# Two joined attentions: score products in groups of four through four shared PSUM banks, bias rows folded, jobs moved to other units

## The chip, the cores and the metric

The program runs on one core of one Trainium2 chip. The time is device microseconds of one execution; for the kernel before there are three, with a median of 2390.02 us (2374.71 to 2392.70). The core's engines are named as in the profile: PE (TensorE, matrix products, with PEld for its weight loads), DVE (VectorE), ACT (ScalarE), POOL (GpSimd) and SP (SyncE, which here only issues transfers).

## The reference, cut to what matters

A two-layer decoder over x of 8 batches x 256 rows x 256 columns, with a context of the same size. Each layer is a self part, a cross part and a feed-forward part of 8 experts, of which each row takes 2; each part's result is added to x and a layer norm follows. Layer 0 has a convolution and a causal cross attention. In layer 1, where the change lies, both parts are attentions of 16 heads of 16 columns:

```python
# self, on x
scores = q @ k.T / sqrt(256); ctx = softmax(scores) @ v
x = layernorm(x + ctx)
# cross, q from the new x, k and v from the context
scores = (x Wq + bq) @ (c Wk + bk).T / 4
top, idx = top_k(scores, 32)              # 32 of 256 per row and head
ctx = softmax(top) @ gathered (c Wv + bv)
x = layernorm(x + ctx Wo + bo)
```

## The kernel before, in words

The program runs eight stages in turn: layer 0's convolution and cross attention, its router and experts, then `paired_attention` (both attentions of layer 1, woven together), then the router and experts of layer 1. The change edits `paired_attention` and the order of some weight loads.

The two attentions form a pipeline over the 8 batches. While the cross attention works on batch i, the self attention is at batch i+1 (the mirrored products, exponentials and normalisation) and at batch i+2 (projections and row maxima). One batch is 16 units. A unit is one half of the columns (m), one half of the query rows (qt) and one pair of heads (j, 0 to 3): 32 columns, so a product of 32 contracted rows and 512 results that fill one PSUM bank.

For each unit the cross attention does this. PE makes the scores (`c_score`), ACT copies them out (`copy_scores`). DVE takes the 32 largest in four rounds, each of a max8 and a match-replace for both heads (`select`). ACT takes the exponentials of all scores (`keep`) and of those left over after the selection (called drop here, function `drop`), POOL subtracts one from the other (`subtract`), so only the kept ones stay. PE turns the result (`c_turn`), ACT copies it (`turned`), and PE gathers the values (`c_gather`). The functions `select` and `drop` tie the engines: select of unit u+1 waits for drop of unit u-1, and drop of u waits for select of u.

The self attention makes each score block twice. `s_score` makes it with queries in rows, and DVE takes row maxima (`s_maximum`); `mirror` makes it with keys in rows and adds the negated maxima by a second product, and ACT takes the exponentials (`exponentials`). The maxima come across by `split_maxima` on POOL and `turn_maxima` on PE.

There are eight PSUM banks: two for self scores, two for cross scores, one for turned probabilities, two for gathered contexts, and one, `j_bank`, through which all projections, turns of x, token rows and output projections pass ("jobs"). Each job is a piece of work on PE and then a copy on ACT, and the next job may start only after that copy. Each engine has its own fixed instruction order, written out by hand in one function `body(i, later, following, third)`: which job stands in which unit is the `if u == ...` lists. Batch 0, 6 and 7 are written out, batches 1 to 5 are a loop. Ahead of them stands an opening: all of self batch 0, most of self batch 1 and the first cross queries and keys. In the loop, SP loads the context of the next batch; at the stage's start it loads all eight experts' second weights, at its end six of the first, and the router stage loads the last two of the first.

## Time and profile before

| | |
|---|---|
| median of three runs | 2390.02 us |
| profiled execution, its own time | 2385.86 us |
| its span, first to last instruction | 2384.1 us |
| busy: PE / DVE / ACT / POOL | 1941.4 / 1390.0 / 812.4 / 667.6 us |
| mean granted clock of TensorE | 0.761 of 2.4 GHz |
| the joined attentions | about 818 to 1942 us; their units from 951.7 to 1918 |

The page gives busy time per engine and the span in 40 slices of 59.6 us. In the timeline, a number in square brackets is how long the engine sat idle before the row and which instruction's end released it. A granted clock of 0.50 means 1.2 GHz and 1.00 means 2.4 GHz. An fp32 product appears in the trace as two instructions.

### The profile page before, as it was taken

What the parts mean: (1) busy time and instruction counts of PE and PEld (TensorE: products, weight loads), DVE (VectorE), ACT (ScalarE), POOL (GpSimd) and SP (SyncE); (2) the same over time, 40 slices, a digit from 0 to 9 for tenths busy, and PEclk for the clock granted to TensorE, in tenths of its full rate; (3) what the DMA queues carried; (4) which work ended last, traced back from release to release, by engine and by line L of the source; (5) the groups of instructions that cost most, each with busy time, mean ns of one, the idle gap of its engine ahead of it and who ended that gap; (6) DMA issues with size and microseconds to landing.
All of it is one profiled execution on the core that took longest, in us unless ns stands there. A gap on an engine that the chain in (4) does not pass through costs nothing. (4 is left out here: it accounts for less than half of the span.)

```text
span 2384.1 us, 37855 instructions
## 1 busy us (share of the span) xinstructions
PE 1941.4 (81%) x9332; PEld 1165.6 (49%) x9333; DVE 1390.0 (58%) x4508; ACT 812.4 (34%) x1709; POOL 667.6 (28%) x895
## 2 busy tenths in 40 slices
PE   5979997599998166989898888988887655999990
PEld 4855555367666123444444444444433343676760
DVE  3544443544443412888878879697989924444445
ACT  1224442011111021655555555555555521111110
POOL 2321110122322102242425252424343410333321
PEclk9999997699999556565656665566665557999995
DMA  8300002000000430000000000000002031111103
GB/s 276 99 10 10 9 9 107 31 33 32 32 33 29 151 100 0 5 1 6 1 5 0 5 0 5 0 1 4 0 6 107 1 115 58 33 33 33 33 29 108
DMA packets 57858, 92.52 MB, mean 39 GB/s; under 512 B 5968, under 2 KB 47760, under 8 KB 57232
## 3 DMA queue, kind: packets, MB, share of 16 engines
q1 hardware_dynamic: 36592, 57.50, 6.9%
q0 software_dynamic: 7488, 20.46, 2.7%
q10 hardware_dynamic: 13664, 13.38, 1.9%
q14 instruction: 84, 0.69, 0.1%
q8 instruction: 30, 0.49, 0.1%
HBM read 74.81 MB, written 16.52 MB: 38 GB/s over the span
## 5 line engine op out<-in xcount | busy, mean ns | idle before, releaser
L1230 POOL TENSOR_TENSOR c_prob<-c_kept,c_prob 128x512 f32<-128x512 f32 x128 | 162.5, 1269 | 588.3 <-ACT c_prob L1716 588.3
L1844 DVE MATCH_REPLACE8 w_up<-c_top,w_up 128x256 f32<-128x256 f32 x768 | 308.3, 409 | 0.7 <-issue 0.4
L2265 PE MATMUL e_u<-w_up,e_xgT 128*128 x624 | 286.1, 602 | 1.9 <-DVE e_xgT L2325 1.4
L1840 DVE MAX8 c_top<-w_up 128x8 f32<-128x256 f32 x768 | 285.7, 413 | 0.8 <-DVE c_top L1840 0.2
L2286 PE MATMUL e_yb<-w_down,e_hidT 128*128 x1248 | 282.5, 380 | 1.1 <-DVE e_hidT L2333 1.1
L2315 ACT ACTIVATE e_hid<-e_raw 128x512 f32<-128x512 f32 x156 | 98.3, 630 | 529.8 <-DVE e_raw L2345 529.8
L2286 PEld LDWEIGHTS e_yb<-w_down,e_hidT 128*128 128x128 f32 x1248 | 231.6, 190 | 30.3 <-issue 2.5
L1416 PE MATMUL c_s<-c_kz,c_qT 32*128 32x512 f32 x256 | 222.2, 962 | 13.7 <-ACT c_kz L1639 12.2
L1426 PE MATMUL c_t<-ident,c_prob 128*128 128x128 f32 x512 | 131.9, 407 | 92.8 <-POOL c_prob L1230 92.6
L1426 PEld LDWEIGHTS c_t<-ident,c_prob 128*128 128x128 f32 x512 | 84.3, 202 | 229.3 <-POOL c_prob L1230 175.6
L2345 DVE TENSOR_TENSOR e_raw<-e_u,r_bias_up 128x512 f32<-128x512 f32 x156 | 107.9, 692 | 147.7 <-PE e_u L2265 147.7
L2265 PEld LDWEIGHTS e_u<-w_up,e_xgT 128*128 128x128 f32 x624 | 114.5, 194 | 117.9 <-issue 117.9
L2353 DVE TENSOR_TENSOR e_y<-e_yb,e_bias_down 128x256 f32<-128x256 f32 x78 | 33.2, 425 | 215.9 <-PE e_yb L2286 215.9
L1824 DVE TENSOR_REDUCE s_neg_max<-s_b 128x2 f32<-128x512 f32 x128 | 82.0, 683 | 128.3 <-PE s_b L1347 128.3
L1347 PE MATMUL s_b<-w_up 32*128 32x512 f32 x256 | 125.7, 968 | 35.3 <-DVE s_neg_max L1824 32.1
L2229 POOL DMA_INDIRECT ys<-e_y,e_place x78 | 77.8, 998 | 240.9 <-DVE e_y L2353 240.9
L1840 DVE MAX8 c_top<-c_scores 128x8 f32<-128x256 f32 x256 | 95.6, 415 | 67.8 <-ACT c_scores L1699 67.7
L2219 POOL DMA_INDIRECT e_xg<-x_rows,e_index x78 | 77.5, 994 | 201.4 <-PE e_x L2254 196.9
L1368 PE MATMUL s_b<-w_up 32*128 32x512 f32 x256 | 121.9, 987 | 7.9 <-ACT w_up L1666 7.1
L1716 ACT ACTIVATE c_prob<-w_up,c_neg_max 128x256 f32<-128x256 f32 x256 | 115.6, 505 | 24.9 <-DVE w_up L1844 24.9
L1708 ACT ACTIVATE c_kept<-c_scores,c_neg_max 128x256 f32<-128x256 f32 x256 | 116.1, 500 | 4.5
L1723 ACT ACTIVATE w_up<-c_t 128x512 f32<-128x512 f32 x128 | 76.4, 597 | 88.6 <-PE c_t L1426 88.1
(309 smaller groups left out, 3175.6 us busy)
## 6 DMA issues: line engine op xcount, KB each, us to landing
w_up<-in_L_up SPq DMA_DIRECT2D x16, 1024.0 KB, 13.6
w_down<-in_L_down SPq DMA_DIRECT2D x16, 1024.0 KB, 12.0
r_bias_up<-in_L_b_up SPq DMA_DIRECT2D x2, 4096.0 KB, 18.3
k_rows<-ys ACTq DMA_DIRECT2D x32, 256.0 KB, 2.9
c_cT<-in_ctxT SPq DMA_DIRECT2D x16, 256.0 KB, 2.7
x_rows<-x_all SPq DMA_DIRECT2D x2, 2048.0 KB, 8.3
x_all<-in_x ACTq DMA_DIRECT2D x1, 2048.0 KB, 13.7
e_bias_down<-in_L_b_down SPq DMA_DIRECT2D x2, 1024.0 KB, 4.3
```

The costliest lines, as they stand in the source:

```text
L1230: nc.gpsimd.tensor_tensor(prob[:, u % 2, :, :], kept[:, u % 2, :, :], prob[:, u % 2, :, :], ALU.subtract).then_inc(c_p_ready, 1)
L1347: nc.tensor.matmul(fold(s_banks[j % 2][:, :], 2), s_both[rows, m, 0, qt * P:(qt + 1) * P], s_alone[rows, m, :, 1, :], start=True, stop=Tru ...
L1368: nc.tensor.matmul(fold(s_banks[j % 2][:, :], 2), s_both[rows, m, 1, kt * P:(kt + 1) * P], s_alone[rows, m, :, 0, :], start=True, stop=False)
L1416: nc.tensor.matmul(fold(c_banks[u % 2][:, :], 2), qT[rows, m, qt * P:(qt + 1) * P], kz[rows, m, :, :], start=True, stop=True).then_inc(c_s ...
L1426: last = nc.tensor.transpose(t_bank[:, c:c + P], prob[:, u % 2, h, kt * P:(kt + 1) * P], g.ident[:, :])
L1708: last = nc.scalar.activation(kept[:, u % 2, h, :], scores[:, u % 2, h, :], ACT.Exp, bias=c_neg_max[:, u % 2, h:h + 1])
L1716: last = nc.scalar.activation(prob[:, u % 2, h, :], rest[:, u % 2, 1, h, :], ACT.Exp, bias=c_neg_max[:, u % 2, h:h + 1])
L1840: nc.vector.max(top8[:, u % 2, h, r, :], src[h]).then_inc(top_step, 1)
L1844: last = nc.vector.match_replace(rest[:, u % 2, r % 2, h, :], top8[:, u % 2, h, r, :], src[h], NEG)
L2265: last = nc.tensor.matmul(up_bank[c][:, :], xgT[:, k, :], g.w_up[:, bass.ds(at, 512)], start=k == 0, stop=k == KC - 1)
L2286: last = nc.tensor.matmul(y_bank[:, 0:D], hidT[:, n, :], g.w_down[:, bass.ds(at, D)], start=n == 0, stop=n == UC - 1)
L2345: nc.vector.tensor_tensor(raw[:, c * 512:(c + 1) * 512], up_bank[c][:, :], r.bias_up[:, bass.ds(e * U + c * 512, 512)], ALU.add)\
```

## The change

- The two self and two cross score banks become four banks that all three families of score products share. `s_score`, `mirror` and `c_score` now make four products, one for each pair of heads, each in its own bank and behind its own wait for that bank; before, the self products came in twos and the cross products singly.
- `copy_scores` copies four units' scores at a time, into a buffer of 8 units that lies in the place of the last two experts' second weights (6 and 7). These two are loaded in the router stage instead.
- The value bias is taken through the output projection once, in the opening, and added to the output bias (`turn_bias`, `project_bias`). The one-row products that added bias rows in `c_v` and `tail` go; POOL adds the one summed bias to each batch instead.
- `match_replace` writes in place, so the left-over scores have one buffer for each unit parity.
- Jobs move: values to unit 1, cross queries and keys of the second half to unit 2, self queries and keys of the next batch to units 6 and 12 (they were in 8 and 11), self maxima on DVE to units 8, 9, 12 and 13 (they were in 9 to 15), self norm moments to unit 9.

```diff
+                                            ALU.add).then_inc(c_added, STEP)
+                    pool.wait_ge(c_added, i + STEP)
+                    nc.gpsimd.tensor_tensor(c_norm.y[:, :, :], c_norm.y[:, :, :], spread(bias[:, :], QT, 1),
                                             ALU.add).then_inc(c_norm.summed, STEP)
...
-                def s_score(i, m, d):
-                    qt = d // 2
-                    n = d % 2 * 2
+                def s_score(i, m, qt, free, count):
                     pe.wait_ge(s_qk_ready, i + (m + 1) * HALF)
-                    if m == 0 and d == 0:
-                        wait_reuse(pe, s_exp_ready, i)
-                    else:
-                        pe.wait_ge(s_max_ready, i + m * HALF + d * 2)
-                    for j in (n, n + 1):
+                    for j in range(PAIRS):
                         rows = slice(32 * j, 32 * j + 32)
-                        nc.tensor.matmul(fold(s_banks[j % 2][:, :], 2), s_both[rows, m, 0, qt * P:(qt + 1) * P],
+                        if free is not None:
+                            pe.wait_ge(free, count + j + 1)
+                        nc.tensor.matmul(fold(banks[j][:, :], 2), s_both[rows, m, 0, qt * P:(qt + 1) * P],
                                          s_alone[rows, m, :, 1, :], start=True, stop=True).then_inc(s_s_ps, 1)
...
+                def mirror(i, m, kt, free, count):
...
-                def c_score(i, u):
-                    m, qt, j = unit(u)
-                    if u % HALF == 0:
-                        pe.wait_ge(c_qk_ready, i + (m + 1) * HALF)
-                    wait_reuse(pe, c_s_read, i + u - 1)
-                    rows = slice(32 * j, 32 * j + 32)
-                    nc.tensor.matmul(fold(c_banks[u % 2][:, :], 2), qT[rows, m, qt * P:(qt + 1) * P],
-                                     kz[rows, m, :, :], start=True, stop=True).then_inc(c_s_ps, 1)
+                def c_score(i, m, qt, free, count):
+                    pe.wait_ge(c_qk_ready, i + (m + 1) * HALF)
+                    for j in range(PAIRS):
+                        rows = slice(32 * j, 32 * j + 32)
+                        pe.wait_ge(free, count + j + 1)
+                        nc.tensor.matmul(fold(banks[j][:, :], 2), qT[rows, m, qt * P:(qt + 1) * P],
+                                         kz[rows, m, :, :], start=True, stop=True).then_inc(c_s_ps, 1)
...
+                    pe.wait_ge(bvT_ready, 1)
+                    for k in range(KC):
+                        last = nc.tensor.matmul(j_bank[:, 0:D], bvT[:, k, :], wc.wo[:, k * D:(k + 1) * D],
+                                                start=k == 0, stop=k == KC - 1)
...
-                        if u + 1 < UNITS:
-                            c_score(i, u + 1)
-                        elif following:
-                            c_score(n, 0)
...
-                            if u in (4, 8):
-                                s_gather(n, u // 4 - 1)
-                            if u < 8:
-                                mirror(n, u // 4, u % 4)
-                        if third and u >= 9:
-                            s_score(n + STEP, (u - 9) // 4, (u - 9) % 4)
+                            if u == 0:
+                                mirror(n, 0, 0, c_s_read, i)
+                            if u == 1:
+                                mirror(n, 0, 1, s_exp_ready, n)
+                            if u == 4:
+                                s_gather(n, 0)
+                                mirror(n, 1, 0, c_s_read, i + PAIRS)
+                            if u == 5:
+                                mirror(n, 1, 1, s_exp_ready, n + HALF)
+                            if u == 7:
+                                s_gather(n, 1)
...
+                            if u == 5:
+                                mirror(n, 1, 1, s_exp_ready, n + HALF)
+                            if u == 7:
+                                s_gather(n, 1)
                         if u:
                             c_turn(i, u - 1)
                         elif later:
                             c_turn(i - STEP, UNITS - 1)
-                        if third and u == 15:
-                            s_score(n + STEP, 1, 3)
-                        if u == 0:
+                        if u == 1:
+                            if not following:
+                                pe.wait_ge(c_qk_ready, i + HALF)
+                            c_v(i)
+                        if u == 2:
+                            pe.wait_ge(c_v_ready, i + STEP)
+                            c_qk(i, 1)
                             if following:
-                                pe.wait_ge(maxT_ready, n + HALF)
-                            c_qk(i, 1)
-                        if u == 2:
+                                c_score(i, 0, 1, s_exp_ready, n + PAIRS)
+                            else:
+                                c_score(i, 0, 1, c_s_read, i)
+                        if u == 3:
                             pe.wait_ge(c_qk_ready, i + STEP)
-                            c_v(i)
-                        if u == 3:
-                            pe.wait_ge(c_v_ready, i + STEP)
                             if following:
                                 turn_maxima(n, 1)
                         if u == 4 and later:
-                            if following:
-                                pe.wait_ge(maxT_ready, n + STEP)
                             c_turn_raw(i - STEP, 1)
                         if u == 5:
                             if later:
                                 turn_context(i - STEP)
+                                pe.wait_ge(c_ctxT_ready, i)
                             if third:
-                                if later:
-                                    pe.wait_ge(c_ctxT_ready, i)
                                 s_turn_x(n + STEP)
-                        if u == 6 and following:
+                        if u == 6:
                             if third:
                                 pe.wait_ge(s_xT_ready, n + 2 * STEP)
-                            elif later:
-                                pe.wait_ge(c_ctxT_ready, i)
-                            s_turn_raw(n, 0)
-                        if u == 7 and later:
                             if following:
+                                s_turn_raw(n, 0)
                                 pe.wait_ge(s_token_ready, n + HALF)
-                            tail(i - STEP)
+                            if third:
+                                s_qk(n + STEP, 0)
+                            if following:
+                                c_score(i, 1, 0, s_exp_ready, n + HALF + PAIRS)
+                            else:
+                                c_score(i, 1, 0, c_s_read, i + PAIRS)
+                        if u == 7:
+                            if third:
+                                pe.wait_ge(s_qk_ready, n + STEP + HALF)
+                            if later:
+                                tail(i - STEP)
                         if u == 8:
                             if later:
                                 pe.wait_ge(c_y_ready, i)
-                            else:
-                                pe.wait_ge(s_token_ready, n + HALF)
+                            if following:
+                                s_turn_raw(n, 1)
                             if third:
-                                s_qk(n + STEP, 0)
-                        if u == 9 and following:
-                            if third:
-                                pe.wait_ge(s_qk_ready, n + STEP + HALF)
-                            s_turn_raw(n, 1)
+                                s_score(n + STEP, 0, 0, c_s_read, i + HALF)
+                        if u == 9 and third:
+                            s_score(n + STEP, 0, 1, s_max_ready, n + STEP)
                         if u == 10:
                             if following:
                                 pe.wait_ge(s_token_ready, n + STEP)
                             if third:
                                 s_v(n + STEP)
+                                c_score(i, 1, 1, s_max_ready, n + STEP + PAIRS)
+                            else:
+                                c_score(i, 1, 1, c_s_read, i + HALF)
...
+                        if u == 12:
+                            if following:
+                                c_turn_x(n)
+                                pe.wait_ge(c_xT_ready, n + STEP)
                             if third:
                                 s_qk(n + STEP, 1)
-                        if u == 13 and following:
+                                s_score(n + STEP, 1, 0, c_s_read, i + HALF + PAIRS)
+                        if u == 13:
                             if third:
-                                pe.wait_ge(s_qk_ready, n + 2 * STEP)
-                            c_turn_x(n)
-                        if u == 14 and following:
-                            c_qk(n, 0)
+                                s_score(n + STEP, 1, 1, s_max_ready, n + STEP + HALF)
+                            if following:
+                                c_qk(n, 0)
+                        if u == 14:
+                            if third:
+                                c_score(n, 0, 0, s_max_ready, n + STEP + HALF + PAIRS)
+                            elif following:
+                                c_score(n, 0, 0, c_s_read, i + HALF + PAIRS)
...
-                def copy_scores(i, u):
-                    act.wait_ge(c_s_ps, i + u + 1)
-                    wait_reuse(act, topk_ready, i + u - 1)
-                    wait_reuse(act, c_kept_ready, i + u - 1)
-                    nc.scalar.activation(scores[:, u % 2, :, :], fold(c_banks[u % 2][:, :], 2), ACT.Copy)\
-                        .then_inc(c_s_read, 1)
+                def copy_scores(i, k):
+                    for u in range(k * PAIRS, (k + 1) * PAIRS):
+                        act.wait_ge(c_s_ps, i + u + 1)
+                        wait_reuse(act, topk_ready, i + u + 1 - HALF)
+                        wait_reuse(act, c_kept_ready, i + u + 1 - HALF)
+                        nc.scalar.activation(scores[:, u % HALF, :, :], fold(banks[u % PAIRS][:, :], 2), ACT.Copy)\
+                            .then_inc(c_s_read, 1)
...
-                        if u + 1 < UNITS:
-                            copy_scores(i, u + 1)
-                        elif following:
+                        if u in (3, 7, 11):
+                            copy_scores(i, u // PAIRS + 1)
+                        if u == 15 and following:
...
-                            last = nc.vector.match_replace(rest[:, u % 2, r % 2, h, :],
-                                                           top8[:, u % 2, h, r, :], src[h], NEG)
+                            last = nc.vector.match_replace(rest[:, u % 2, h, :], top8[:, u % 2, h, r, :], src[h], NEG)
...
+                s_maximum(STEP, 1, 0)
+                dve.wait_ge(bias_ps, 1)
+                nc.vector.tensor_tensor(bias[:, :], j_bank[:, 0:D], wc.bo[:, :], ALU.add).then_inc(bias_ready, 1)
...
                         select(i, u)
                         if u == 8 and later:
                             c_norm.vector_moments(nc, dve, i - STEP)
-                        if u == 10 and following:
+                        if u == 9 and following:
                             s_norm.vector_moments(nc, dve, i + STEP)
-                        if u >= 9 and third:
-                            s_maximum(i + 2 * STEP, (u - 9) // 4, (u - 9) % 4)
-                        if u == 15 and third:
-                            s_maximum(i + 2 * STEP, 1, 3)
+                        if u in (8, 9, 12, 13) and third:
+                            s_maximum(i + 2 * STEP, (u - 8) // PAIRS, u % PAIRS)
...
-                    g.load_down(sp, a["L1_down"], range(E))
+                    g.load_down(sp, a["L1_down"], range(6))
...
+            g.load_down(sp, a["L1_down"], range(6, E))
...
```

The order of instructions on PE, at three places. First the opening, from the end of the first self queries/keys of batch 0's second half (`s_b` are the score banks, `s_pieces` the maxima on their way, `s_maxT` the turned maxima, `s_o` the gathered contexts). Before:

```order
376 L1347 MATMUL s_b<-w_up 128x512 x8
377 L1354 MATMUL s_j<-ident,s_pieces 128x128 x4
378 L1368 MATMUL s_b<-w_up 128x512 x2
379 L1373 MATMUL s_b<-s_maxT,ones 128x512 x2
380 L1368 MATMUL s_b<-w_up 128x512 x2
381 L1373 MATMUL s_b<-s_maxT,ones 128x512 x2
```

Now:

```order
376 L1347 MATMUL s_b<-w_up 128x512 x8
377 L1354 MATMUL s_j<-ident,s_pieces 128x128 x4
378 L1363 MATMUL s_b<-w_up 128x512 x4
379 L1368 MATMUL s_b<-s_maxT,ones 128x512 x4
380 L1363 MATMUL s_b<-w_up 128x512 x4
```

The mirrored products and the products that add the maxima to them now alternate in fours.

Second, PE in units 6 to 8 of batch 0 (`c_t` is the turned probabilities, `c_s` the cross scores, `c_o` and `s_o` the gathers, `s_j` with a 128x256 product a projection, with `ident` a turn). Before:

```order
450 L1397 MATMUL s_j<-ident,w_up 128x128 x4
451 L1416 MATMUL c_s<-c_kz,c_qT 128x512
452 L1442 MATMUL c_o<-w_up,c_val 32x128 x8
453 L1368 MATMUL s_b<-w_up 128x512 x2
454 L1373 MATMUL s_b<-s_maxT,ones 128x512 x2
455 L1426 MATMUL c_t<-ident,c_prob 128x128 x4
456 L1416 MATMUL c_s<-c_kz,c_qT 128x512
457 L1385 MATMUL s_o<-w_up 32x256 x16
458 L1426 MATMUL c_t<-ident,c_prob 128x128 x4
459 L1304 MATMUL s_j<-w_up 128x256 x2
460 L1307 MATMUL s_j<-w_up 128x256 x2
```

Now:

```order
430 L1392 MATMUL s_j<-ident,w_up 128x128 x4
431 L1310 MATMUL s_j<-w_up 128x256 x2
432 L1313 MATMUL s_j<-w_up 128x256 x2
433 L1410 MATMUL s_b<-c_kz,c_qT 128x512 x4
434 L1436 MATMUL c_o<-w_up,c_val 32x128 x8
435 L1380 MATMUL s_o<-w_up 32x256 x16
436 L1420 MATMUL c_t<-ident,c_prob 128x128 x8
```

The self queries and keys (128x256) stand before the turn of unit 6 now, and behind that of unit 7 before.

Third, PE in units 11 to 13 of batch 0. Before:

```order
474 L1397 MATMUL s_j<-ident,c_raw 128x128 x4
475 L1304 MATMUL s_j<-w_up 128x256 x2
476 L1307 MATMUL s_j<-w_up 128x256 x2
477 L1416 MATMUL c_s<-c_kz,c_qT 128x512
478 L1347 MATMUL s_b<-w_up 128x512 x2
479 L1426 MATMUL c_t<-ident,c_prob 128x128 x4
```

Now:

```order
447 L1392 MATMUL s_j<-ident,c_raw 128x128 x4
448 L1420 MATMUL c_t<-ident,c_prob 128x128 x4
449 L1295 MATMUL s_j<-ident,c_xb 128x128 x4
450 L1310 MATMUL s_j<-w_up 128x256 x2
451 L1313 MATMUL s_j<-w_up 128x256 x2
452 L1347 MATMUL s_b<-w_up 128x512 x4
```

The second half's self queries and keys now stand behind the turn of unit 11 and the turn of the cross x, and the first four products that need them follow at once.

## Rows read from the trace of the kernel before

**Rows 1.** The page, span in 40 slices: DVE busy and clock, tenths.

```profile
DVE  3544443544443412888878879697989924444445
...
PEclk9999997699999556565656665566665557999995
```

**Rows 2.** Windows of the stage: us, busy of PE, PEld, DVE, ACT, POOL, clock, DMA.

```profile
1310.00:1430.00 120.00, 102.39 (x439) 51.51 (x439) 98.08 (x383) 66.15 (x149) 42.96 (x40) 0.63 0.01 3
...
1790.00:1930.00 140.00, 90.65 (x370) 46.20 (x370) 123.50 (x512) 71.63 (x164) 51.63 (x43) 0.55 0.12 46
```

**Rows 3.** Groups by line, 900 to 2000: busy us, mean ns, idle before.

```profile
L1840 DVE MAX8 c_top<-c_scores 128x8 f32<-128x256 f32 x256 | 95.6, 415 | 67.8 <-ACT c_scores L1699 67.7
```

**Rows 4.** Timeline of DVE: start, us, row, idle before in brackets.

```profile
1330.49 0.76 DVE L1840 MAX8 c_top<-c_scores 128x8 f32<-128x256 f32 x2 [2.02 <-ACT c_scores L1699]
...
1379.01 0.75 DVE L1840 MAX8 c_top<-c_scores 128x8 f32<-128x256 f32 x2 [4.46 <-ACT c_scores L1699]
1397.65 0.75 DVE L133 BATCH_NORM_STATS2 c_stats<-c_y 128x6 f32<-128x256 f32 x2 [6.80 <-POOL c_y L1220]
1414.55 0.75 DVE L133 BATCH_NORM_STATS2 s_stats<-s_y 128x6 f32<-128x256 f32 x2 [2.79 <-POOL s_y L1215]
1454.06 1.29 DVE L1824 TENSOR_REDUCE s_neg_max<-s_b 128x2 f32<-128x512 f32 x2 [2.16 <-PE s_b L1347]
1457.40 0.75 DVE L1840 MAX8 c_top<-c_scores 128x8 f32<-128x256 f32 x2 [2.05 <-ACT c_scores L1699]
...
1905.05 0.74 DVE L1840 MAX8 c_top<-c_scores 128x8 f32<-128x256 f32 x2
1910.82 0.74 DVE L1840 MAX8 c_top<-c_scores 128x8 f32<-128x256 f32 x2
```

**Rows 5.** Timeline of ACT, POOL and PE in unit 5 of that batch.

```profile
1367.11 0.93 ACT L1716 ACTIVATE c_prob<-w_up,c_neg_max 128x256 f32<-128x256 f32 x2
1368.12 1.26 POOL L1230 TENSOR_TENSOR c_prob<-c_kept,c_prob 128x512 f32<-128x512 f32 x1 [6.93 <-ACT c_prob L1716]
...
1373.13 1.12 PE L1289 MATMUL s_j<-ident,c_ctx 128*128 128x128 f32 x4 [2.66 <-POOL c_ctx L1200]
...
1376.80 0.89 ACT L1716 ACTIVATE c_prob<-w_up,c_neg_max 128x256 f32<-128x256 f32 x2
```

**Rows 6.** Timeline: products (two rows at 1376.14 together), jobs, and their copies.

```profile
1336.33 1.01 ACT L1639 ACTIVATE c_kz<-s_j,c_bk_masked,pair_mask 128x256 f32<-128x256 f32 x2
...
1376.14 1.21 PE L1416 MATMUL c_s<-c_kz,c_qT 32*128 32x512 f32 x1
1376.14 1.22 PE L1368 MATMUL s_b<-w_up 32*128 32x512 f32 x2
...
1384.00 2.08 PE L1368 MATMUL s_b<-w_up 32*128 32x512 f32 x4
...
1397.92 1.03 PE L1304 MATMUL s_j<-w_up 128*128 128x256 f32 x4
...
1399.85 0.60 ACT L1628 ACTIVATE w_up<-s_j 128x512 f32<-128x512 f32 x1 [0.64 <-PE s_j L1307]
1400.35 1.26 ACT L1630 ACTIVATE w_up<-s_j,pair_mask 128x512 f32<-128x512 f32 x2
...
1410.40 3.62 PE L1323 MATMUL s_j<-w_up 128*128 128x256 f32 x8
```

**Rows 7.** Timeline of the opening: a round of maxima, a round of exponentials.

```profile
857.80 2.08 PE L1347 MATMUL s_b<-w_up 32*128 32x512 f32 x4 [1.44 <-DVE s_neg_max L1824]
...
870.94 1.09 ACT L1666 ACTIVATE w_up<-s_b 128x512 f32<-128x512 f32 x2 [2.59 <-PE s_b L1373]
```

**Rows 8.** Windows, columns as in Rows 2.

```profile
1390.00:1394.00 4.00, 4.00 (x9) 1.68 (x8) 0.84 (x5) 0.36 (x1) 0.00 (x0) 0.50 0.00 0
1398.00:1402.00 4.00, 3.78 (x29) 2.23 (x30) 3.83 (x17) 3.23 (x7) 0.00 (x0) 1.00 0.00 0
```

**Rows 9.** Transfers issued from 1900 on: KB each, us to landing.

```profile
w_up<-in_L_up SPq DMA_DIRECT2D x2, 1024.0 KB, 18.8
```

208 lines of the change are left out of this document (107 added, 101 removed).

## The prediction

> **What bounds the kernel now.** I read the page first: its slices show VectorE (DVE) at 9 in few of the slices 16 to 32 and TensorE (PE) at a granted clock of 5 to 6 tenths there, while the feed-forward parts run at 9 [rows 1]. Only that stage, the joined attentions of layer 1, is edited. The second view, busy time by stretch, shows no engine full in it: in 120 us PE is busy 102.4 and DVE 98.1 [rows 2]. Third, the groups by line: DVE idled 67.7 us for score copies [rows 3]. Fourth, DVE's timeline over one batch of the loop, from 1330.49 to 1457.40, 126.9 us: seven waits of over a microsecond, three for score copies in units 5 to 7 (7.05 together, the largest, 4.46, shown), then 6.80, 2.79, 2.16 and 2.05, together 20.9 [rows 4]. The other 106 us are DVE's own work, and a unit of the selection takes it 5.77 us (1905.05 to 1910.82). So DVE is the engine to feed, and the waits say who feeds it late. Fifth, all engines in one unit [rows 5]: the second exponentials of a unit (line 1716, "drop") at 1367.11, POOL's difference, a turn on PE, a job in the one shared bank j, its copy on ScalarE (ACT), and the next drop at 1376.80, 9.7 us later. DVE may not start unit u+1 before drop u-1: several links over 5.77 in a row make it wait.
>
> **The sum.** It is made against the profiled 2385.86 us (span 2384.1); the median shown, 2390.02, is 4.2 more, and the differences are added to the median.
>
> *Products four at a time.* Each product is two instructions. At 1.2 GHz two products in two row groups take 2.08 us for both halves (1384.00); at 1376.14 three ran together, and each one's first half took 1.2 us, no longer than alone [rows 6]. Bounds for four: 2.1, or 4.2 if pairs run in turn; the nearest row is the triple, so 2.1. Per batch the 16 single products become 4 groups and the other two families halve, some 45 us less PE. PE isn't what DVE waits for by itself, so I price this only where it stands in a chain. The Trainium skill, "TensorEngine Tiling (Array Packing)", Tiling Modes and Theoretical Speedup, has four tiles of 32 rows working independently, up to 4x.
>
> *The opening, before the loop.* A block of eight self maxima is four rounds of 2.08 (PE) [rows 7], 1.29 (DVE) [rows 4] and hand-overs, 3.5 us each, 14.0. With four banks the last product ends at 2.1+2.4+0.1+2.1 = 6.8 and the last maximum at 7.5. A mirrored block is four rounds of 3.68 (2.59 of waiting and 1.09 of exponentials) [rows 7], 14.7; with four banks two rounds of 2.1+0.64+2.3+0.1, 10.2. First block: the projection queued behind its products starts 4.3 sooner; second block 6.5; mirrored blocks 4.5 twice, and 2 where the first group overlaps the maxima. Batch 1's opening part is 910.3 to 951.7, 41.4. New: products 6.8, projection 3.8, its copies 2.0, then at once the scores of the second half (today they stand behind a turn of x and the cross projection), 17.7 when the bias sum is added; turn 1.1, copy 0.7, projection 3.8, copies 1.5, product 2.1, copy 0.6 and hand-overs: 27.9, saved 13.5. Together 35. The bias steps (two transposes, two products, a copy, an add) stand in it, and PE was at full clock for part of 901 to 914: I take **-28** (bounds -10, if pairs run in turn, and -35).
>
> *The loop, five batches.* A link with PE job J and copy a is 1.4 (POOL), 1.2 (c_turn), J, 0.15, a, 0.9: 3.65+J+a. J is 3.6 us at 1.2 GHz (1410.40) and 1.9 at 2.4 (twice 1.03, overlapping, from 1397.92); a is 0.6 for a job of one copy, 1.5 for cross queries/keys (0.5 and 1.01), 1.9 for self ones (0.60 and 1.26) [rows 6]. Walked from a batch's start, cold / warm:
> unit 0: keep 1.2, exponentials, copy, drop behind DVE: 6.8/6.8.
> unit 1: gather 1.1 and mirror 2.75 before c_turn 1.2, values 3.6, copy, drop: 9.3/6.3.
> unit 2: cross queries/keys, 3.65+3.6+1.5: 8.75/6.6.
> unit 3: ACT alone, four copies 2.4, keep 1.2, two copies, drop: 5.8/5.8.
> unit 4: gather 3.6 and mirror hold PE till 3.4, exponentials till 5.8, three copies 1.8, drop: 8.6/6.3.
> unit 5: unchanged, 9.8/8.8 (9.7 now).
> unit 6: token turn and copy 1.9, self queries/keys, moved here from unit 8: 3.65+1.9+3.6+1.9 = 11.05/8.45.
> unit 7: product 2.1, gathers 1.1 and 3.6 before c_turn, tail 3.6, copy, drop: 10.2/6.4.
> Then 4.2 for the difference and two adds until the cross sum stands, which DVE takes behind unit 8: at 74.5 or 59.7, where today it stands at 67.2 (1397.65-1330.49). Score copies ahead of time save little here: the copy that DVE waits for comes 1.1 us behind a drop that it needs anyway. Behind that, the self moments no longer wait (-2.8), nor the last maxima and first scores (-4.2). But DVE now has its maxima (1,0) behind unit 12, and their products come only after drop 11, the turn of x and its copy, the self queries/keys and their copies, and the product: 12.25 cold, 8.65 warm, plus 1.0 of the drop, against 5.77 of work: a new wait of 7.5 or 3.9.
> Which clock? The mean is 0.63 now [rows 2]. It is 1.00 behind a dense gather, and 0.50 in the tail with its one-row bias products, though PE is busy 4.00 of 4.00 us [rows 8]. Those rows go, and groups of four fill the array; but PE pauses oftener. So a mix: links of 8, 8.4, 5.8, 6.6, 9.6, 10.7 and 6.8 behind the 6.8, 62.7, give 66.9 for the sum, and 59.0 behind it (52 of work, a wait of 7) against 59.7. That is 126 against 126.9 to 129. I take -1.6 each, **-8** (bounds -45, all warm, and +45, all cold).
>
> *Other batches.* Batch 0 has no tail: **-3**. Batch 6 has no unit-12 job: **0** (-5 to +5). The last hardly waits today, and the extra add makes its sum later: **+3**. After it two bias products less (1.2 each) and one add more (1.3): **-1**.
>
> *At nothing:* the replacement in place (same instruction, same waits), cT released earlier, and two w_down loads moved behind the routing's: 2 MB more, where the last 2 MB landed in 18.8 us (issued at 1951), and the experts begin at 2004 [rows 9]. Without that cover they would cost 5 us.
>
> Sum: -28-8-3+0+3-1 = -37: **2353 us**, -1.6%. About 1% is what a measurement of this kernel can tell from no change.
>
> **Rivals.**
> *Warm loop, 0.22.* Denser groups and no bias rows hold the clock at 2.4 GHz. For it: the 1.00 of [rows 8]. Against: in unit 5 PE still idles 2.66 us for POOL [rows 5] and is cold there. -28-45-1-3: 2313. Its floor, DVE never waiting, is 12 less again in each of five batches: about 2253.
> *Cold loop, 0.22.* PE has less to do and pauses oftener, so it stays at 1.2 GHz, as from 1790 on, where the clock is 0.55 and only cross work is left at the end [rows 2]. +45-28: 2407 at the worst, half of it 2385, no change. The Trainium skill, "TensorE: Matmul & The Clock Gate", Part 1, has the low clock as the default that activity lifts; by that, less PE work is slower PE work, and the time 2385 to 2407. The cold end of the stage agrees.
> *Slower, 0.12.* Four row groups don't run as one. Then mirrors in units 1 and 4 cost 2.75 more, products in units 7 and 12 2.1: +9.7 in each of five batches and +14 in the other two, opening -10: 2390+48-8+14-10 = 2434. It decides once a group of four takes over 3.2 us. For it: no row shows four at once, and in the loop each product has its own wait and register step in front. Against: three at once cost nothing.
> *It doesn't do what it says, 0.04:* groups arrive late, DVE still waits for score copies; no change.
>
> **Numbers.** The forecast has 0.40. Faster by over 1% (under 2366): most of it and the warm case, 0.56. Within 1%: the cold case and edges of the forecast, 0.29. Slower by over 1% (over 2414): 0.15. The range for 8 in 10 is 2285 to 2408: the warm case is in without its floor, the cold case in, the slow rival out.
>
> **What would show it.** Right: four products in about 2.1 us; the opening 28 us shorter; in a batch no wait for score copies but one of 6 to 8 us for the cross sum at unit 8, and a new one of 4 to 8 us for s_b products behind unit 12; PE busy some 65 of 120 us. Wrong: no wait behind unit 12; batches under 118 or over 132 us; a clock over 0.75 or at 0.50 throughout; groups of four over 3 us.

## The result, and the profile after

The changed kernel takes 2288.31 us (median of four runs, 2288.00 to 2291.07) against 2391.18 (2374.71 to 2392.70) for the kernel before: a ratio of 0.959, 95% interval 0.955 to 0.963. The forecast was 2353 us, range 2285 to 2408. The sign was right, the size was not: -4.1% where -1.6% was forecast. The profiled execution's span is 2286.2 us, 97.9 less than before.

The page of the kernel after, its span in 40 slices (here of 57.2 us); it answers to [rows 1]:

```profile
PE   5979997499999447656555555655645356999990
...
DVE  2544444444444443988888979798999814444435
...
PEclk9999999599999757767677777786856577999995
```

From slice 17 to slice 30 PE is mostly busy 5 to 6 tenths where it was 8 to 9, and its granted clock is mostly 7 where it was 5 or 6. DVE is still the engine to feed.

Windows of one whole batch of the loop, first before, then after (columns as in [rows 2]):

```profile
1330.50:1457.40 126.90, 110.21 (x472) 55.21 (x468) 104.95 (x409) 69.83 (x156) 48.02 (x49) 0.62 0.01 3
```

```profile
1267.00:1388.00 121.00, 68.57 (x460) 40.67 (x459) 104.36 (x409) 68.59 (x156) 49.28 (x49) 0.74 0.01 3
```

PE is busy 69 of 121 us where it was 110 of 127, and the clock is 0.74 where it was 0.62; DVE's own work, 104.4 us, is what it was (105.0). (The 120 us of [rows 2] are not a whole batch.)

DVE's timeline, after: the first selection, then every wait of over a microsecond in the batch that starts at 1266.87; it answers to [rows 4]:

```profile
906.56 0.75 DVE L1870 MAX8 c_top<-w_down 128x8 f32<-128x256 f32 x2 [4.54 <-ACT w_down L1727]
...
1266.87 0.75 DVE L1870 MAX8 c_top<-w_down 128x8 f32<-128x256 f32 x2 [2.75 <-issue]
1318.13 0.75 DVE L1870 MAX8 c_top<-w_down 128x8 f32<-128x256 f32 x2 [4.24 <-ACT w_down L1727]
1326.76 0.75 DVE L133 BATCH_NORM_STATS2 c_stats<-c_y 128x6 f32<-128x256 f32 x2 [2.77 <-POOL c_y L1224]
1362.99 2.49 DVE L1855 TENSOR_REDUCE s_neg_max<-s_b 128x2 f32<-128x512 f32 x4 [6.04 <-PE s_b L1347]
1387.92 0.75 DVE L1870 MAX8 c_top<-w_down 128x8 f32<-128x256 f32 x2 [2.72 <-issue]
```

(The score copies now lie in the place of the weights `w_down`.) In units 0 to 7 of this batch DVE has no wait of over a microsecond. What is left is the first score copy of unit 8, the cross sum behind it, the self products behind unit 12, and 2.7 us at the turn from one batch to the next, for which no engine is named.

The 98 us, read off the starts of the batches' first selections in both traces:

| stretch | before | after | difference | forecast |
|---|---|---|---|---|
| first selection of the stage at | 951.7 | 906.6 | -45.1 | -28 |
| batch 0 | 118.8 | 116.3 | -2.5 | -3 |
| batches 1 to 5, each | 128.2 | 120.9 | -7.3 (x5: -36.2) | -1.6 (x5: -8) |
| batch 6 | 108.9 | 97.9 | -10.9 | 0 |
| batch 7, to its cross sum | 118.6 | 114.8 | -3.7 | +2 |
| all behind it | 445.4 | 446.0 | +0.6 | 0 |

By the last line the two weight loads that were priced at nothing cost nothing that can be seen: all behind the stage's last sum took 0.6 us more.

### The profile page after: what moved, and what is told of

The parts are those of the page before. It is cut to its first block and busy times, and to the rows that moved or that the text cites. A ratio compares the mean times of both kernels' runs of the same rounds, so it can differ in the third digit from the quotient of the medians.

```text
span 2286.2 us, 37790 instructions
## 1 busy us (share of the span) xinstructions
PE 1602.2 (70%) x9274; PEld 1056.0 (46%) x9275; DVE 1385.5 (61%) x4509; ACT 804.2 (35%) x1710; POOL 677.8 (30%) x903
## 5 line engine op out<-in xcount | busy, mean ns | idle before, releaser
L1420 PE MATMUL c_t<-ident,c_prob 128*128 128x128 f32 x512 | 116.0, 367 | 327.6 <-POOL c_prob L1234 321.4
L1234 POOL TENSOR_TENSOR c_prob<-w_up,c_prob 128x512 f32<-128x512 f32 x128 | 162.3, 1268 | 526.9 <-ACT c_prob L1744 526.6
L1420 PEld LDWEIGHTS c_t<-ident,c_prob 128*128 128x128 f32 x512 | 74.8, 183 | 394.0 <-POOL c_prob L1234 325.4
L1744 ACT ACTIVATE c_prob<-w_up,c_neg_max 128x256 f32<-128x256 f32 x256 | 115.8, 503 | 97.9 <-DVE w_up L1874 97.8
L1736 ACT ACTIVATE w_up<-w_down,c_neg_max 128x256 f32<-128x256 f32 x256 | 116.1, 500 | 4.6
L1870 DVE MAX8 c_top<-w_down 128x8 f32<-128x256 f32 x256 | 95.2, 413 | 37.0 <-ACT w_down L1727 26.4
L948 DVE TENSOR_REDUCE c_neg_max<-c_b 128x2 f32<-128x256 f32 (+1 forms) x128 | 63.7, 552 | 67.1 <-PE c_b L739 66.0
L1874 DVE MATCH_REPLACE8 w_up<-c_top,w_down 128x256 f32<-128x256 f32 x256 | 102.9, 408 | 0.7 <-issue 0.2
L2363 DVE COPY e_hidT<-e_t 128x512 f32<-128x512 f32 x156 | 100.6, 686 | 4.2 <-PE e_t L2305 1.0
## 6 DMA issues: line engine op xcount, KB each, us to landing
x_all<-in_x ACTq DMA_DIRECT2D x1, 2048.0 KB, 13.5
```

The source lines that it names most:

```text
L1234: nc.gpsimd.tensor_tensor(prob[:, u % 2, :, :], kept[:, u % 2, :, :], prob[:, u % 2, :, :], ALU.subtract).then_inc(c_p_ready, 1)
L1420: last = nc.tensor.transpose(t_bank[:, c:c + P], prob[:, u % 2, h, kt * P:(kt + 1) * P], g.ident[:, :])
L1736: last = nc.scalar.activation(kept[:, u % 2, h, :], scores[:, u % HALF, h, :], ACT.Exp, bias=c_neg_max[:, u % 2, h:h + 1])
L1744: last = nc.scalar.activation(prob[:, u % 2, h, :], rest[:, u % 2, h, :], ACT.Exp, bias=c_neg_max[:, u % 2, h:h + 1])
L1870: nc.vector.max(top8[:, u % 2, h, r, :], src[h]).then_inc(top_step, 1)
L1874: last = nc.vector.match_replace(rest[:, u % 2, h, :], top8[:, u % 2, h, r, :], src[h], NEG)
```

## The experiments

Eleven kernels, each timed in turn with the kernel before. A "loop batch" is the mean of batches 1 to 5, "first" the start of the first selection in the profiled execution.

| kernel | median us | ratio to before | loop batch | first |
|---|---|---|---|---|
| before | 2391 (2379 to 2385 beside the experiments) | 1 | 128.2 | 951.7 |
| after | 2288.3 | 0.959 (0.955 to 0.963) | 120.9 | 906.6 |
| x1 after, old concurrency | 2473.7 | 1.039 (1.035 to 1.043) | 143.4 | 920.1 |
| x2 after, bias rows back | 2311.9 | 0.972 (0.968 to 0.975) | 123.4 | 908.5 |
| x3 before, no bias rows | 2303.7 | 0.968 (0.965 to 0.972) | 116.3 | 953.0 |
| x6 before, bias at full height | 2308.1 | 0.969 (0.965 to 0.972) | 116.9 | 953.1 |
| v1 after, maxima later | 2271.7 | 0.955 (0.951 to 0.958) | 118.2 | 907.2 |
| v3 v1 and two job moves | 2271.1 | 0.953 (0.950 to 0.957) | 118.8 | 911.1 |
| x4 after, one job put back | 2311.6 | 0.966 (0.962 to 0.971) | 125.6 | 909.7 |
| x5 after, filler turns | 2290.2 | 0.959 (0.955 to 0.963) | 120.8 | 906.7 |
| x7 after, batches written out | 2280.3 | 0.957 (0.954 to 0.961) | 118.6 | 911.8 |
| v6 old loop, new opening, folded bias | 2265.3 | 0.951 (0.948 to 0.955) | 115.9 | 907.1 |
| v8 v6 and three steps | 2245.0 | 0.939 (0.935 to 0.943) | 112.6 | 914.5 |

**x1: are the four products side by side what pays?** The groups stay, but in a group the third self product waits for the second, and each cross product for the one before; the mirrored ones go pair by pair with their added maxima.

```diff
                         if free is not None:
                             pe.wait_ge(free, count + j + 1)
+                        if j == 2:
+                            pe.wait_ge(s_s_ps, i + m * HALF + qt * PAIRS + 2)
...
                         pe.wait_ge(free, count + j + 1)
+                        if j:
+                            pe.wait_ge(c_s_ps, i + m * HALF + qt * PAIRS + j)
```

> The changed kernel (2288 us), but with the old concurrency: self products run two by two and cross products one by one, each behind the end of the one before; places, jobs and buffers stay. Theory A (products of four side by side lift the granted clock, 0.50 to 0.82 in the opening from 834 to 850, and shorten what stands ahead of the turns): the clock in the loop falls from 0.75 to about 0.65, a batch of the loop from 121.6 us to about 127, the opening grows by 20, in all 2340 to 2360 us. Rival B (the score copies ahead of time and the moved jobs made the gain, the products were never on the path): 2288 to 2305 us, also with a lower clock.

Measured 2473.7 us, 185 over the changed kernel and 83 to 95 over the one before. B is out. A had the direction, and its own numbers too small: a batch of 143.4, not 127. x1 is not the order of before: there the cross products stood one to a unit, here four in a row stand in one place. A cross group, from PE's timeline of x1:

```profile
1370.18 8.45 PE L1418 MATMUL s_b<-c_kz,c_qT 32*128 32x512 f32 x8
```

Four products as a block of 8.45 us stand ahead of a turn, where the old order spread them over four units: a group is only good side by side. The same groups in the changed kernel, cold and warm:

```profile
1272.37 2.09 PE L1363 MATMUL s_b<-w_up 32*128 32x512 f32 x8
1285.09 1.14 PE L1410 MATMUL s_b<-c_kz,c_qT 32*128 32x512 f32 x8
```

And the clock. A stretch of the opening, first before, then after, then x1:

```profile
834.00:850.00 16.00, 10.51 (x24) 4.12 (x24) 5.16 (x8) 1.66 (x4) 1.22 (x5) 0.60 1.10 348
```

```profile
834.00:850.00 16.00, 12.36 (x50) 6.25 (x52) 10.11 (x18) 2.88 (x5) 1.46 (x6) 0.82 0.83 264
```

```profile
834.00:850.00 16.00, 13.91 (x32) 6.67 (x33) 5.06 (x8) 2.35 (x4) 1.22 (x5) 0.50 0.92 292
```

x1 keeps PE busiest of the three, 13.91 of 16 us, and is granted 0.50, the 1.2 GHz level throughout; the changed kernel is busy less and is granted 0.82. The three windows hold different stretches of the opening, so they compare clocks and not the same products; over the whole opening, from 818 us to the first selection, the clock is 0.56 before, 0.70 after and 0.63 in x1. A batch of x1's loop:

```profile
1202.00:1344.00 142.00, 113.11 (x452) 53.64 (x454) 104.55 (x407) 69.19 (x154) 49.30 (x49) 0.62 0.01 2
```

The clock is 0.62 at 113 of 142 us busy, in the changed kernel 0.74 at 69 of 121. How much of x1's 22.5 us a batch is the products' own time and how much the clock isn't separated. In the opening x1 still starts its first selection at 920.1: of the 45 us some 32 are what x1 keeps (the four banks and the new order of the opening), 13.5 the products side by side and the clock with them.

**x2 and x3: the bias rows, at both ends.** x2 puts the one-row products back into the changed kernel and drops the second POOL add; x3 takes them out of the kernel before, and leaves the value and output biases out.

```diff
-                                                    wc.wv[:, k * D:(k + 1) * D], start=k == 0, stop=k == KC - 1)
+                                             wc.wv[:, k * D:(k + 1) * D], start=k == 0, stop=False)
+                        last = nc.tensor.matmul(j_bank[:, t * D:(t + 1) * D], g.ones_row[:, :], wc.bv[0:1, :],
+                                                start=False, stop=True)
```

> The changed kernel with the one-row bias products back in the values and in the output projection, and without the second POOL add of each batch. Theory A: these are 4 products of about 1.2 us each in a batch, behind links with slack at unit 1, and on the way to the cross sum at unit 8, where the POOL add of 1.27 us falls away: 2288 plus 0 to 10 us, clock in the loop at least 0.72. Rival C (the one-row products are what held the clock down before): the clock in the loop falls below 0.68 and the time goes over 2310 us.

> The kernel before, with the one-row bias products of the joined attentions left out (their biases are not added). Theory A: the clock of the loop stays near 0.62, and the time falls by at most 15 us, to 2375 to 2391. Rival C (one-row products hold the clock down): clock over 0.68 in the loop and below 2360 us.

x2: 2311.9, 24 more, as rival C has it, but with the clock of the loop still at 0.72 to 0.74, as theory A has it: neither holds whole. Its one-row products ran at full clock, two in 0.69 us:

```profile
1285.61 0.69 PE L1335 MATMUL s_j<-c_bv,ones_row 1*128 1x256 f32 x2
```

x3: 2303.7, 75 less, far beyond theory A's 15; the clock of the loop is 0.68. So in the old order the bias rows alone were worth 12 us a batch, more than all that the whole change gave there. PE in the values job, kernel before:

```profile
1345.52 1.92 PE L1330 MATMUL s_j<-c_wv,c_cT 128*128 128x256 f32 x4
1347.37 1.22 PE L1332 MATMUL s_j<-c_bv,ones_row 1*128 1x256 f32 x2
...
1350.52 1.22 PE L1332 MATMUL s_j<-c_bv,ones_row 1*128 1x256 f32 x2
```

The job lasts 6.2 us, and 3.62 without the two rows in x3. The same happens in the output projection: 5.2 us of each batch directly, if both links are waited for in full. The other 7 or so of the 12 comes behind them, by difference. The ten microseconds behind the values job, kernel before, then x3:

```profile
1350.00:1360.00 10.00, 10.00 (x38) 4.13 (x36) 9.59 (x41) 5.91 (x13) 1.34 (x2) 0.50 0.11 26
```

```profile
1317.00:1327.00 10.00, 10.00 (x99) 4.92 (x100) 10.00 (x42) 9.19 (x23) 2.55 (x2) 1.00 0.11 26
```

PE is busy all of the time in both, at 1.2 GHz with the rows and at 2.4 without, and gets 99 instructions done instead of 38.

The four kernels together, as the mean batch of the loop:

| us | one-row products in | out |
|---|---|---|
| old order | 128.2 (before) | 116.3 (x3) |
| new order | 123.4 (x2) | 120.9 (after) |

(v6, the old order with the bias folded, has 115.9.) The two parts don't add. With the rows in, the new order gains 4.8; without them it loses 4.6. The rows cost 11.9 in the old order and 2.5 in the new, where they run at full clock. So of this change's 7.3 us a batch 4.8 came with the new order and 2.5 with the rows, though the rows alone would have given more than both.

**x6: the rows' time, or the clock?** The bias products stay in the kernel before, but contract 128 rows.

```diff
-                        last = nc.tensor.matmul(j_bank[:, t * D:(t + 1) * D], g.ones_row[:, :], wc.bv[0:1, :],
+                        last = nc.tensor.matmul(j_bank[:, t * D:(t + 1) * D], g.ident[:, :], wc.bv[:, :],
```

> The kernel before, each one-row bias product replaced by a product of the same 256 columns with 128 contracted rows (the identity against the bias spread over all rows), so that the result and the count of instructions stay. The kernel before without these products took 2304 us against 2379, its loop batch 116 us against 128. Theory D (the time of the products themselves, about 5 us of each batch in two links that DVE waits for): 2365 to 2391 us, no change from before. Rival E (one contracted row of 128 is what lets the granted clock fall; the clock was 0.50 from 1350 to 1360 behind them and 1.00 in the same place without them): the clock of the loop rises from 0.62 to 0.68, and 2310 to 2345 us.

2308.1 us, within 5 of leaving them out and 2 under E's range. E holds and D is out: the products are as many as before and the gain is there. PE's timeline of x6 in the values job:

```profile
1313.59 1.06 PE L1332 MATMUL s_j<-c_bv,ident 128*128 128x256 f32 x2
...
1316.11 0.60 PE L1332 MATMUL s_j<-c_bv,ident 128*128 128x256 f32 x2
```

And the window of x6 from there on:

```profile
1316.00:1326.00 10.00, 10.00 (x84) 4.79 (x84) 10.00 (x43) 8.47 (x20) 2.55 (x2) 1.00 0.08 26
```

The second of them runs in 0.60 us: the clock has risen inside the job, where with one-row products it stayed at 1.2 GHz. In the old order this is shown; what about the one row does it (the height itself, or the change of height from product to product) the runs don't tell apart, and x2 shows that the rows need not hold the clock.

**v1 and v3: the new wait behind unit 12.** v1 sets the second half's maxima behind selections 13 and 14, and their products and the first cross scores a unit later. v3 adds two moves in units 5 to 7.

```diff
-                        if u in (8, 9, 12, 13) and third:
-                            s_maximum(i + 2 * STEP, (u - 8) // PAIRS, u % PAIRS)
+                        if u in (8, 9, 13, 14) and third:
+                            s_maximum(i + 2 * STEP, (u - 8) // PAIRS, u % PAIRS - u // 13)
```

> The changed kernel with one move: the self maxima of the second half stand behind the selections of units 13 and 14 instead of 12 and 13, the second group of their products in unit 14, the next batch's first cross scores in unit 15. If the wait of 6 to 7 us behind unit 12 is a pure loss (the products come at 1362.99 where the selection of unit 12 ended at 1356.9, and selection 13 could run in between), a batch with third self work loses 6 us of it: six batches, 2288 - 36 = 2252 us. Rival: the first cross scores then come too late and the wait returns at the next batch's first selection, which waits 2.7 us already: 2280 to 2295 us.

> The changed kernel with three moves: the self maxima of the second half one unit later (2272 us alone); in unit 5 the turn of the self x ahead of the turn of the cross context, while POOL still normalises; the self queries and keys of the first half behind the output projection in unit 7 instead of ahead of it in unit 6. If the waits at unit 8 (5.0 for the score copy behind the sixth exponentials, 2.8 for the cross sum) hang on the links of units 5 and 6, they shrink by 5 us a batch: about 2245 us. Rival: the link of unit 7 becomes the long one, and the first self scores come late for their maxima behind unit 8: 2265 to 2275 us.

v1: 2271.7 us, 17 less, half of what was expected; a batch of 118.2. The wait is smaller and somewhere else, as DVE's timeline of v1 shows in the batch from 1256.58 on:

```profile
1365.05 2.48 DVE L1853 TENSOR_REDUCE s_neg_max<-s_b 128x2 f32<-128x512 f32 x4 [2.96 <-PE s_b L1347]
```

The second block of maxima waits 3.0 now instead of the first 6.0; the wait for the score copy of unit 8 is 5.0 (4.2 before the move), the one for the cross sum still 2.8. v3 is no better than v1: the wait at unit 8 went, and the one for the cross sum grew from 2.8 to 6.9. The time is the one that v3's rival gave, 2265 to 2275.

**x4: one job put back** (the self queries and keys of the first half from unit 6 to unit 8).

```diff
+                                pe.wait_ge(s_token_ready, n + STEP)
+                                s_qk(n + STEP, 0)
                                 s_score(n + STEP, 0, 0, c_s_read, i + HALF)
```

> The changed kernel with one job put back: the self queries and keys of the first half of the batch after next stand in unit 8 again (behind the turn of the self rows), not in unit 6. If the 10.5 us link of unit 6 (10.45 between the sixth and seventh exponentials) is what makes the score copy of unit 8 late, the wait of 4.2 there goes and the cross sum comes 5.5 us sooner; but the first self maxima then come later behind unit 8 and take most of it back: 2275 to 2290 us. If job places do not matter for the loop's first half: 2285 to 2291 us.

2311.6 us, 23 more, and neither expectation: the wait at unit 8 fell to 0.9, but the cross sum is waited for 5.7 us and the self products behind it 4.6, and the clock of the batch fell to 0.68. With groups of four, the place of this job is worth 4.7 us a batch.

**x5: fill PE's idle time.**

```diff
+                    for c in range(4):
+                        nc.tensor.transpose(t_bank[:, c * P:(c + 1) * P], g.ident[:, :], g.ident[:, :])
                     pe.wait_ge(c_p_ready, i + u + 1)
```

> The changed kernel with four idle turns (128 x 128, identity by identity, results overwritten) ahead of each turn of probabilities, while PE waits for POOL there. If idle time of TensorE is what lets the granted clock fall in units 5, 6 and 12 (0.58 to 0.74 there), the clock of the loop rises from 0.75 to over 0.85 and the links with jobs shorten by 1 to 3 us each: 2265 to 2280 us. Rival: the filler (1.1 us at the low clock, 0.66 at the high one) stands in the links itself where PE is late, or the clock does not rise: 2290 to 2310 us.

2290.2 us, no change; PE is busy 77 us of a batch, not 69, and the clock is 0.76, not the 0.85 that was hoped for. Filler of this size buys nothing here.

**x7: the wait with no name at the batch's start.** In the loop only; batches 0 and 6 end without it.

```diff
-            body(0, False, True, True)
-            with engine.Fori(STEP, (B - 3) * STEP + 1, STEP) as i:
-                body(i, True, True, True)
-            body(last_base - STEP, True, True, False)
-            body(last_base, True, False, False)
+            for b in range(B):
+                body(b * STEP, b > 0, b < B - 1, b < B - 2)
```

> The changed kernel with batches 1 to 5 of the joined attentions written out on the five engines instead of looped. In the loop DVE idles 2.6 to 2.75 us at each of the four turns from one iteration to the next, with nothing to wait for in the profile, and not at the step from batch 0 or to batch 6. If the turn of the loop costs this: 4 x 2.7 = 11 us less, 2277 us. Rival (a late score copy hides behind it, or written-out instructions are fetched more slowly): 2288 us or more.

2280.3 us, 8 less. The waits at the batches' starts are gone and batches 1 to 5 take 118.6, together 11.6 less, as forecast; 5 us of it go to the opening, whose first selection comes at 911.8. Why that is later stays open. The Trainium skill, "Runtime: NRT & Kernel Launch", Instruction fetch mechanics, has a taken branch to a far target stall until its page of instructions is fetched; the runs agree in that the loop's turn costs 2.7 us and the written-out one nothing, but no record here shows the fetch.

**v6 and v8: put together what paid.** v6 is the kernel before with the folded bias and with the opening in fours, over both pairs of banks:

```diff
+        obanks = s_banks + c_banks
...
-                for d in range(4):
-                    s_score(0, 0, d)
+                s_score4(0, 0, 0, None, 0)
+                s_score4(0, 0, 1, s_max_ready, 0)
```

> The kernel before with two parts of the change alone: the bias folded once (POOL adds it), and the opening in groups of four over the four score banks; the loop keeps two self and two cross banks, single cross products and all its old job places. If the gain of 98 us is the opening (45) and the bias rows (75 alone), less 5 us in each batch of the loop for the moved jobs: 2304 - 45 + 7 batches x 1.3 for the POOL add = 2268 us, and a batch of 117 us. Rival (groups of four are worth something in the loop too, and the old loop loses it): 2290 us or more.

2265.3 us, 23 faster than the changed kernel, at 2268 expected. The opening and the bias rows together give more than the whole change, and with the rows gone the new order of the loop costs 5 us a batch against the old one: 120.9 to 115.9. DVE's waits in a batch of v6, 1248.87 to 1364.87:

```profile
1307.60 0.75 DVE L133 BATCH_NORM_STATS2 c_stats<-c_y 128x6 f32<-128x256 f32 x2 [5.69 <-POOL c_y L1226]
1361.60 1.29 DVE L1880 TENSOR_REDUCE s_neg_max<-s_b 128x2 f32<-128x512 f32 x2 [2.16 <-PE s_b L1352]
```

With 1.98 at the batch's turn these are 9.8 us; the changed kernel has 15.8 (4.24, 2.77, 6.04 and 2.72). The difference stands at unit 8, 7.0 against 5.7, and above all in the wait for self products, 6.0 behind unit 12 against 2.2 near the batch's end. Which of its parts (groups, shared banks, moved jobs) costs most was not taken apart. v8 writes v6's batches out, swaps the two turns of unit 5, and lets POOL add bias and x ahead of time:

```diff
+                def c_shift(i):
+                    pool.wait_ge(c_ct_ps, i + STEP)
+                    nc.gpsimd.tensor_tensor(c_ctx[:, :, :], fold(batch_of(g.x_all, i), QT), spread(bias[:, :], QT, 1),
+                                            ALU.add).then_inc(c_added, STEP)
```

> The old loop with the new opening and the folded bias (2265 us), and three steps more: batches written out (measured 8 us on the changed kernel), the self x turned ahead of the cross context in unit 5 (the context still comes when POOL has it, so the exponentials behind it come 1.8 us sooner), and POOL adds the bias to x ahead of time, while it waits for the projection, so that one add of 1.27 us instead of two stands before the cross sum, for which DVE waits 5.7 us a batch: 8 + 7 x (1.3 to 3.1) = 17 to 30 us less, 2235 to 2248 us. Rival: the wait for the cross sum is taken over by the next wait behind it: 2250 to 2258 us.

2245.0 us, 0.939 of before (0.935 to 0.943), 43 us under the changed kernel, within the 2235 to 2248 expected. In its batch from 1247.65 on three waits over 0.9 us are left, the largest 3.86 for the cross sum, where v6 had 5.69.

## Why the prediction was right or wrong, by its own steps

- **What bounds the kernel: right.** DVE's work stayed at 104.4 us a batch, and the gain is in its waits.
- **Products four at a time: right.** 2.09 us cold for a group, bound 2.1 to 4.2. The Trainium skill, "TensorEngine Tiling (Array Packing)", Tiling Modes, has different tiles of the array run products in parallel; the trace agrees, as one such product takes 2.07 us cold in the kernel before (at 1358.29). PE busy was put at 65 of 120 us; it is 69 of 121.
- **The opening: right in kind, too small by 17 us.** The shape holds (the first gather 21.2 us earlier where 17.3 was worked out; from the first self products of batch 1 to the first selection 21.0 where 27.9 was). The sum of 35 was shaded to 28 for the bias steps and for a stretch at full clock in the old opening; the new opening ran warm far more than the old: 0.70 of full clock against 0.56 over the whole of it.
- **The loop: the term that failed,** -8 forecast, -36 measured. The step is "Which clock? So a mix": links of 8, 8.4, 5.8, 6.6, 9.6, 10.7 and 6.8 behind 6.8. Measured between the dropped exponentials of that batch (1273.03, 1278.79, 1286.47, 1291.22, 1296.40, 1306.11, 1316.56, 1321.84) they are 5.8, 7.7, 4.8, 5.2, 9.7, 10.5 and 5.3 behind 6.2: the links of units 5 and 6 as priced, those of units 1, 3, 4 and 7 one to two us shorter. The cross sum stood 59.9 us into the batch, not 66.9. That the warm walk has 59.7 is in part luck: units 2, 5 and 6 took 4.0 us more than its links and units 0, 1, 3, 4 and 7 took 4.5 less, and at units 0 and 1 the drop came 0.1 us behind DVE's own selection, so there the links were not what set the pace. Behind the sum 61.2 where 59.0 was forecast: 52 of work, a wait of 6.0 (7 priced) and 2.7 at the loop's turn (nothing priced). Also the base was one batch of 126.9; the mean of five was 128.2. The bounds, -45 and +45, aren't the walk's own: its ends, 74.5 + 59.5 and 59.7 + 55.9, are 7 us a batch over and 11 under 126.9.
- **Why the mix was wrong.** The bias rows' own time went into the walk unnamed (J is 3.6 where the values job and the projection had taken 6.2), and the clock that they hold down was settled by a guess half way, although [rows 8] had it: 0.50 at 4.00 of 4.00 us busy. x3 and x6 show what the rows were worth in the old order, 12 us a batch, with x6 separating clock from time. But x2 shows that in the new order they are worth 2.5 and leave the clock at 0.72 to 0.74, and x1, with the rows out and the groups one by one or in pairs, has 0.62. By these two runs, what lifted the clock of the changed loop from 0.62 to 0.74 is the groups side by side, not the missing rows. By link the clock was 0.88, 0.77, 1.00, 1.00, 0.77, 0.56 and 1.00 in units 1 to 7, lowest in unit 6, where PE had stood 2.88 us before the turn.
- **The rival "cold loop" and its rule fell.** It had less PE work make a slower PE. Busy time fell from 110 of 127 us to 69 of 121, and the clock rose from 0.62 to 0.74. The Trainium skill, "TensorE: Matmul & The Clock Gate", Part 1, ties the clock to how busy the array is; read as the share of time that the profile calls busy, that does not hold in these runs, where ten microseconds without a pause run at 0.50 behind the one-row products and ten without a pause at 1.00 in the same place without them (x3). The "warm loop" rival, 2313, was nearest in time, and had its 0.22; but the loop wasn't at 2.4 GHz throughout, and even this rival left out 17 us of the opening and batch 6.
- **The new wait behind unit 12: right,** 6.0 to 7.0 where 4 to 8 was written.
- **"No wait for score copies": wrong.** One of 4.2 us stays at unit 8, for the copies that stand behind the seventh dropped exponentials. And the 2.05 at the batch's start, put down to a score copy in [rows 4], did not go: it is 2.7 in the trace after, and x7 shows that it belongs to the loop's turn.
- **The signs of being wrong were too wide.** None of them came: there is a wait behind unit 12, the batch is 120.9 (118 to 132 was allowed), the clock 0.74 (0.75 was the limit) and a group 2.1 us. A batch between 118 and 126 left room for 8 us a batch that the sum didn't have.
- **Batch 6, priced at 0: -10.9.** It was not walked. It had 12.1 us of waits before (1.3, 2.3, 2.4, 4.5, 1.6), and has 2.9 after; leaving the rows out of the old order gives 7.6 us of it (x3, 101.3), the new order with the rows in 7.0 (x2, 101.9). **The last batch, +2: -3.7.** The second add was counted, and of the rows only the two of the last projection. With the rows in, this stretch is 119.5 in the new order (x2) against 118.6 before, and 113.5 with them out of the old (x3): the rows are what it gained by.
- **At nothing:** the weight loads and the replacement in place cost nothing, as said.

## What to carry to other kernels

Before a product is priced by its duration, look at the clock of what runs behind it: a product of one contracted row, between full ones, can cost more behind it than it takes itself (here some 7 us a batch against 5), and the same product at full height (the identity against a bias spread over the rows) can be nearly free. Measure the parts of a change one by one and together: here the new order was worth having only while the rows were in, and the rows alone were worth more than both. Group products that use different rows of the array, but only where they do run side by side, and keep them out of the chain where they don't. And walk every stretch of a pipeline, the written-out ends too: a change that is judged by one batch of the loop misses a good tenth of its gain at the ends.

## What the runs showed of the hardware

- In the old order TensorE was granted 1.2 GHz behind one-row products while it was busy all the time (10.00 of 10.00 us at 0.50); with 128 rows in the same places it rose to 2.4 GHz inside the job (1.06 us for the first two, 0.60 for the next two). In the new order the one-row products themselves ran at 2.4 GHz (0.69 us for two, against 1.22).
- Four products of 32 rows in four row groups took 2.09 us at 1.2 GHz and 1.14 at 2.4; one alone took 2.07 and 1.12. With the groups side by side the loop's clock was 0.74 at 69 of 121 us busy, with the same products in pairs or one by one 0.62 at 113 of 142.
- The turn of the loop cost DVE 2.6 to 2.75 us with no named cause; written out, it was gone.
- Filler turns in PE's idle time raised its busy time by 8 us a batch and its clock only from 0.74 to 0.76.
